# The opening of a linear-attention stage: weights in two transfers, first cast on ScalarE, small vectors first, a bank per turned half, value weights split later

### What is the reference?

```python
def _linear_attention(x, Wq, Wk, Wv, Wo):          # x is already normalised
    Q = _phi((x @ Wq).reshape(b, t, H, DH)).transpose(0, 2, 1, 3)
    K = _phi((x @ Wk).reshape(b, t, H, DH)).transpose(0, 2, 1, 3)   # phi = elu + 1
    V = (x @ Wv).reshape(b, t, H, DV).transpose(0, 2, 1, 3)
    S = jnp.cumsum(jnp.einsum('bhti,bhtj->bhtij', K, V), axis=2)
    z = jnp.cumsum(K, axis=2)
    num = jnp.einsum('bhti,bhtij->bhtj', Q, S)
    den = jnp.maximum(jnp.einsum('bhti,bhti->bht', Q, z), EPS_DEN)[..., None]
    out = (num / den).transpose(0, 2, 1, 3).reshape(b, t, H * DV)
    return out @ Wo
x = x + _linear_attention(_layernorm(x, ln1_g, ln1_b), Wq, Wk, Wv, Wo)
...
# x is (2, 2048, 256) f32, H=16, DH=DV=64. Behind this stage follow a feed-forward
# part, a softmax attention and a mixture of 8 experts.
```

### Which lines change?

The rows of step 0 are both loaded by the sync queue. The key weights come in two transfers of 512 columns each, with a semaphore each; the high part of the first is cast by ScalarE instead of VectorE. The two vectors of the first normalisation are loaded first in ScalarE's queue instead of GpSimd's. The second turned half of step 0 has a bank of its own, so it does not wait for the first to be taken. The first key product waits for each half of the features by itself. GpSimd begins the value weights' split only when the first half of the query weights is split. TensorE runs 34 matmuls of the identity that nobody reads: 18 ahead of the variance, 8 behind it, 8 behind the turns.

```diff
--- before.py
+++ after.py
@@ -201,6 +201,11 @@
         U = bank("upd")
         TURNED = [[TR, TR], [TR, NUM[1]], [TR, TR], NUM]
 
+        def turned_bank(k, g, c):
+
+            return NUM[1] if k == 0 and g == 0 and c else TURNED[k][c]
+
+
         w_ld = sem("w_ld")
         in_ld = [sem("wk_ld"), sem("wq_ld")]
         in_split = [sem("wk_split"), sem("wq_split")]
@@ -210,6 +215,7 @@
         x_first_ld = [sem(f"x_first_ld{i}") for i in range(2)]
         gain_ld = sem("gain_ld")
         made = sem("made")
+        wk_rest_ld = sem("wk_rest_ld")
         set_up = sem("set_up")
         late_ld = sem("late_ld")
         late_split = [sem(f"{n}_split") for n in ("wv", "wf1", "wf2")]
@@ -217,7 +223,7 @@
 
 
         var_ready, rstd_ready, norm_ready, norm_turned, norm_taken = (
-            [sem(f"{n}{k + 1}") for k in range(4)] for n in ("var_ready", "rstd_ready", "norm_ready", "norm_turned", "norm_taken"))
+            [sem(f"{n}{k + 1}") for k in range(3)] for n in ("var_ready", "rstd_ready", "norm_ready", "norm_turned", "norm_taken"))
         keys_turned, keys_taken = sem("keys_turned"), sem("keys_taken")
         k_full, k_exp, k_phi = sem("k_full"), sem("k_exp"), sem("k_phi")
         q_full, q_exp, q_phi = sem("q_full"), sem("q_exp"), sem("q_phi")
@@ -263,9 +269,11 @@
 
         @block.sync
         def _(sp):
-            sp.dma_start(x_norm[:, 0:NT // 2, :], xs[:, 0:NT // 2, :]).then_inc(x_first_ld[0], 16)
-            for i, name in enumerate(("L0_attn_Wk", "L0_attn_Wq")):
-                sp.dma_start(staged(i), by_chunk(a[name])).then_inc(in_ld[i], 16)
+            for i in range(2):
+                sp.dma_start(x_norm[:, 2 * i:2 * i + 2, :], xs[:, 2 * i:2 * i + 2, :]).then_inc(x_first_ld[i], 16)
+            for loaded, cols in ((in_ld[0], slice(0, 512)), (wk_rest_ld, slice(512, 1024))):
+                sp.dma_start(staged(0)[:, :, cols], by_chunk(a["L0_attn_Wk"])[:, :, cols]).then_inc(loaded, 16)
+            sp.dma_start(staged(1), by_chunk(a["L0_attn_Wq"])).then_inc(in_ld[1], 16)
             sp.wait_ge(small_ld, SMALL)
             sp.dma_start(wo[:, :, :], by_chunk(a["L0_attn_Wo"])).then_inc(w_ld, 16)
             for dst, name in ((kw, "L0_ffn_k_w"), (vw, "L0_ffn_v_w")):
@@ -307,9 +315,6 @@
 
         @block.gpsimd
         def _(pool):
-            for dst, name in ((ln1g, "L0_attn_ln1_g"), (ln1b, "L0_attn_ln1_b")):
-                pool.dma_start(dst[:, :], a[name].rearrange("(c p) -> p c", p=P),
-                               allow_slow_non_contiguous=True).then_inc(gain_ld, 16)
             pool.memset(minus_half[:, :], -0.5).then_inc(made, 1)
             pool.wait_ge(made, 1)
             pool.memset(ident[:, :], 0.0).then_inc(made, 1)
@@ -348,6 +353,8 @@
                     pool.dma_start(stage, src[:, rows, :]).then_inc(late_ld, 16)
                     loaded.n += 16
                     pool.wait_ge(late_ld, loaded.n)
+                    if i == 0 and half == 0:
+                        pool.wait_ge(in_split[1], 4)
                     for k in range(2):
                         part = (slice(None), slice(k * 512, k * 512 + 512)) if n == 1 else (slice(2 * k, 2 * k + 2), slice(None))
                         high, low = (w[:, m, rows, :][:, part[0], part[1]] for m in range(2))
@@ -423,9 +430,10 @@
 
                 w = (wk, wq)[i]
                 cols = slice(512 * half, 512 * half + 512)
-                v.wait_ge(in_ld[i], 16)
-                for c in range(DC):
-                    v.tensor_copy(w[:, 0, c, cols], staged(i)[:, c, cols]).then_inc(in_split[i], 1)
+                if i or half:
+                    v.wait_ge(in_ld[1] if i else wk_rest_ld, 16)
+                    for c in range(DC):
+                        v.tensor_copy(w[:, 0, c, cols], staged(i)[:, c, cols]).then_inc(in_split[i], 1)
                 v.wait_ge(in_split[i], 4 * half + 2)
                 for c in range(DC):
                     v.tensor_tensor(w[:, 1, c, cols], staged(i)[:, c, cols], w[:, 0, c, cols],
@@ -727,7 +735,9 @@
 
         @block.scalar
         def _(s):
-            s.dma_start(x_norm[:, NT // 2:NT, :], xs[:, NT // 2:NT, :]).then_inc(x_first_ld[1], 16)
+            for dst, name in ((ln1g, "L0_attn_ln1_g"), (ln1b, "L0_attn_ln1_b")):
+                s.dma_start(dst[:, :], a[name].rearrange("(c p) -> p c", p=P),
+                            allow_slow_non_contiguous=True).then_inc(gain_ld, 16)
             for dst, name in ((ln2g, "L0_attn_ln2_g"), (ln2b, "L0_attn_ln2_b")):
                 s.dma_start(dst[:, :], a[name].rearrange("(c p) -> p c", p=P),
                             allow_slow_non_contiguous=True).then_inc(small_ld, 16)
@@ -736,6 +746,9 @@
             s.dma_start(kb[:, :], a["L0_ffn_k_b"].rearrange("(p o) -> p o", o=1), allow_slow_non_contiguous=True).then_inc(small_ld, 16)
             s.dma_start(own_step[:, :], a["own_step"]).then_inc(small_ld, 16)
             s.dma_start(vb[:, :], a["L0_ffn_v_b"].rearrange("(o n) -> o n", o=1).broadcast_to([P, LAT])).then_inc(small_ld, 16)
+            s.wait_ge(in_ld[0], 16)
+            for c in range(DC):
+                s.activation(wk[:, 0, c, 0:512], staged(0)[:, c, 0:512], ACT.Copy).then_inc(in_split[0], 1)
             s.wait_ge(gain_ld, 32)
             s.activation(first_exp[:, :], ln1g[:, :], ACT.Exp)
 
@@ -743,9 +756,9 @@
 
                 s.wait_ge(norm_turned[k], g * DC + c + 1)
                 if gain is None:
-                    s.activation(dst[:, c, :], TURNED[k][c][:, :], ACT.Copy).then_inc(norm_taken[k], 1)
+                    s.activation(dst[:, c, :], turned_bank(k, g, c)[:, :], ACT.Copy).then_inc(norm_taken[k], 1)
                 else:
-                    s.activation(dst[:, c, :], TURNED[k][c][:, :], ACT.Identity, bias=shift[:, c:c + 1], scale=gain[:, c:c + 1])\
+                    s.activation(dst[:, c, :], turned_bank(k, g, c)[:, :], ACT.Identity, bias=shift[:, c:c + 1], scale=gain[:, c:c + 1])\
                      .then_inc(norm_taken[k], 1)
 
             def exponential(full, done, g, n, use, bank):
@@ -848,9 +861,9 @@
             def turn_norm(k, g, c, src):
                 if k < 3:
                     pe.wait_ge(norm_ready[k], g * NT + NT)
-                if c and TURNED[k][c] is TURNED[k][c - 1]:
+                if c and turned_bank(k, g, c) is turned_bank(k, g, c - 1):
                     pe.wait_ge(norm_taken[k], g * DC + c)
-                turn([src[:, t, c * P:(c + 1) * P] for t in range(NT)], norm_turned[k], TURNED[k][c])
+                turn([src[:, t, c * P:(c + 1) * P] for t in range(NT)], norm_turned[k], turned_bank(k, g, c))
 
             def project(dst, lhs, rhs, full, chunks=DC):
                 for c in range(chunks):
@@ -866,18 +879,16 @@
                     last = pe.matmul(dst, lhs(i, c), rhs(j, c), start=(k == 0), stop=(k == len(products) - 1))
                 last.then_inc(full, 1)
 
-            def pair_projection(w, n, into, full):
+            def pair_projection(w, n, into, full, ready=None, count=0):
                 split_project(into[:, :], lambda i, c: w[:, i, c, n * P:(n + 1) * P],
-                              lambda j, c: feat_parts[:, j, c, :], full)
+                              lambda j, c: feat_parts[:, j, c, :], full, ready, count)
 
             def key_projection(g, n):
-                if n == 0:
-                    pe.wait_ge(feat_split, g * DC + DC)
                 if n == 3 and g >= 2:
                     pe.wait_ge(v2_taken, g - 1)
                 if n >= 4:
                     pe.wait_ge(k_phi, g * PAIRS + n - 3)
-                pair_projection(wk, n, Z[n % 4], k_full)
+                pair_projection(wk, n, Z[n % 4], k_full, feat_split if n == 0 else None, g * DC)
 
             def query_projection(g, n):
                 if n == (0 if g else 2):
@@ -1163,9 +1174,18 @@
                     if j >= FC - 3 and j < FC - 1 and not last:
                         query_projection(g + 1, j - FC + 3)
 
+            def wake(n):
+
+                for _ in range(n):
+                    pe.matmul(U[:, 0:P], ident[:, :], ident[:, :], start=True, stop=True)
+
             pe.wait_ge(made, 3)
-            for c in range(DC):
-                turn_norm(0, 0, c, xn)
+            wake(18)
+            pe.wait_ge(var_ready[0], 1)
+            wake(8)
+            turn_norm(0, 0, 0, xn)
+            turn_norm(0, 0, 1, xn)
+            wake(8)
             for n in range(PAIRS):
                 if n % 4 == 0:
                     pe.wait_ge(in_split[0], n + 4)
```

### Where does the old version spend its time?

How to read it: one execution, slowest core, us unless ns; L and a number is a source line. 1 busy time by engine, 2 the same in 40 slices (tenths; PEclk the granted TensorE clock), 3 DMA queues, 4 the chain that set the end, 5 groups by cost and what they waited for, 6 DMA issues and landing times. The chain is left out here.

```text
span 836.3 us, 13402 instructions; the slowest of 8 cores (833.4 to 836.3 us)
## 1 busy us (share of the span) xinstructions
PE 792.9 (95%) x5282; PEld 561.4 (67%) x5282; DVE 503.0 (60%) x951; ACT 356.6 (43%) x604; POOL 166.2 (20%) x249
## 2 busy tenths in 40 slices
PE   3899999999999999999999897799999999999997
PEld 2688878898878888889889693122222222279997
DVE  5744564554554654664543557768888888376555
ACT  1731144611263512263422221267777777742121
POOL 2452020003020000010300001047888000200001
PEclk9999999999999999999999999599999999999999
DMA  7410000004010000010000011233443111200000
GB/s 192 132 52 27 1 30 23 1 2 9 2 63 20 1 1 2 13 45 1 29 2 1 1 46 55 75 117 89 134 144 92 28 40 26 54 1 1 1 1 26
DMA packets 20733, 32.98 MB, mean 39 GB/s; under 512 B 7633, under 2 KB 13993, under 8 KB 20417
## 3 DMA queue, kind: packets, MB, share of 16 engines
q0 software_dynamic: 4832, 16.46, 7.4%
q1 hardware_dynamic: 14399, 15.31, 6.6%
q10 hardware_dynamic: 1440, 0.36, 0.3%
HBM read 27.43 MB, written 4.57 MB: 38 GB/s over the span
## 5 line engine op out<-in xcount | busy, mean ns | idle before, releaser
L1459 DVE TENSOR_REDUCE tops<-raw 128x1 f32<-128x1024 f32 x128 | 151.8, 1219 | 35.2 <-PE raw L1566 35.1
L1543 ACT ACTIVATE pt<-shifted 128x512 f32<-128x512 f32 x242 | 133.0, 598 | 45.1 <-PE shifted L1596 44.0
L1566 PE MATMUL raw<-ks,qs 72*128 72x512 bf16 x256 | 94.2, 411 | 11.4 <-DVE tops L1459 4.8
L1596 PE MATMUL shifted<-qs,ks 96*128 96x512 bf16 x242 | 93.8, 394 | 0.6 <-ACT pt L1543 0.5
L1596 PEld LDWEIGHTS shifted<-qs,ks 96*128 96x128 bf16 x242 | 23.1, 98 | 94.5 <-ACT pt L1543 71.4
L971 PE MATMUL num_den<-vt,work 128*128 128x65 f32 x512 | 70.6, 262 | 0.0
L1607 PE MATMUL av<-pt,v_all 128*9 128x512 f32 x512 | 67.8, 602 | 0.1
L971 PEld LDWEIGHTS num_den<-vt,work 128*128 128x128 f32 x512 | 67.0, 191 | 0.2
L857 PE MATMUL upd<-wo,work 128*128 128x256 f32 x256 | 58.1, 380 | 0.8 <-ACT work L778 0.8
L857 PEld LDWEIGHTS upd<-wo,work 128*128 128x128 f32 x256 | 47.6, 190 | 8.3 <-issue 1.4
L901 PE MATMUL acc<-wv,feat_parts 128*128 128x512 f32 x192 | 52.5, 409 | 0.0
(11 more groups left out here) (243 smaller groups left out, 1376.8 us busy)
## 6 DMA issues: line engine op xcount, KB each, us to landing
w_in<-in_L_ffn_w POOLq DMA_DIRECT2D x16, 512.0 KB, 5.2
ks<-k_parts SPq DMA_DIRECT2D x12, 288.0 KB
x<-in_x POOLq DMA_DIRECT2D x4, 512.0 KB, 4.5
x<-in_L_attn_Wf POOLq DMA_DIRECT2D x4, 512.0 KB, 4.2
x_norm<-in_x POOLq DMA_DIRECT2D x3, 512.0 KB, 5.2
k_parts<-parts SPq DMA_DIRECT2D x12, 128.0 KB, 2.4
qs<-q_parts SPq DMA_DIRECT2D x15, 72.0 KB
kT<-in_L_attn_Wk SPq DMA_DIRECT2D x1, 1024.0 KB, 10.8
```

The costliest lines, as they stand in the source:

```text
L1459: v.tensor_reduce(tops[:, g % 2, tile, half:half + 1], S1[u % 2][:, :], axis=AX.X, op=ALU.max)\
L1543: s.activation(pt[:, r % (2 * PARTIALS), :], score_bank(r), ACT.Exp, scale=KPH ** -0.5).then_inc(exp_done, 1)
L1566: last = pe.matmul(S1[unit % 2][:, part * 512:(part + 1) * 512], qs[0:STACK, h % KEY_SETS, tile * P:(tile + 1) * P], ks[0:STACK, h % KEY_S ...
L1596: pe.matmul(score_bank(r), ks[0:ROWS, h % KEY_SETS, c * P:(c + 1) * P], qs[0:ROWS, h % KEY_SETS, :], start=True, stop=True).then_inc(shift ...
```

### How long did it take before?

| what | value |
| --- | --- |
| time, median of 3 runs | 839.01 us (838.96 to 840.67) |
| the profiled execution, its time | 838.08 us |
| its span on the slowest core | 836.3 us (cores 833.4 to 836.3) |
| TensorE matmul busy | 792.9 us, 95% of the span |
| VectorE / ScalarE / GpSimd busy | 60% / 43% / 20% |
| window 0 to 11 us: matmul busy, DMA | 0.10 us, 140 GB/s |
| window 11 to 16.6 us: matmul busy, DMA | 2.08 us, 277 GB/s |
| window 21.5 to 38 us: matmul busy | 14.33 us of 16.5 |

### What was predicted before the run?

TensorE was taken to bound the kernel after the opening (busy 49.01 of 50 us). Start 2.3 us and rate 2.1 us make 4.4 us, plus 0.1 us for the overlap: 839.0 - 4.5 = 834.5 us, range 831.8 to 837.8 us.

### Did it help?

The kernel needs nearly the same time, 0.43% less.

The changed kernel takes 836.91 us (median of 9 runs, beside 839.73 us for the kernel before in as many). One execution of the nine (917.41 us) and a few in the experiments ran in a disturbed state and are left out of the ratios, the means and all comparisons. The ratio of the rest is 0.9957, with a 95% interval of 0.9947 to 0.9967: 3.6 us less, between 2.8 and 4.5 us.

A forecast was written before the change was run, and what follows sets the result against it.

The forecast's parts named there:

- The start: First key product: starts near 14.3 us instead of 16.61 us, 2.3 us earlier, through ScalarE's cast and turns without waits.
- The rate: First twelve matmuls of the key product: identity matmuls fill TensorE's idle time ahead, 2.96 us instead of 5.09, gaining 2.1 us.
- The overlap of the two splits: GpSimd's value split beside VectorE's query split: moves to the other query half, 0 to 2 us gained, counted 0.1 us.
- The other side: First value product: stands still for the held-back value split longer than the opening gained, about 841 us; chance of slower 0.04.
- Whatever the opening gains should reach the end.: Behind the opening: nothing waits for a fixed moment, so the opening's gain, forecast at 4.5 us in all, reaches the end.

The follow-up runs named there:

- two more kernels with the same opening: The changed kernel without holding the value weights' split back (ratio 0.9944), and the changed kernel with 16 more identity matmuls in the late wait (ratio 0.9940).

### Why was the prediction right, and where it was off?

The main cause of the measured outcome is that the opening reaches the first scores (the first product of queries with keys) earlier by 4.5 us in the mean of the cores, at 40.36 us instead of 44.85 us, and TensorE, which is busy nearly all the time behind it, hands that on: at the last turn of the stage, 430 us later, 4.4 us are still there. About half of it is idle time of TensorE filled with matmuls that nobody reads, about half is the reordering: with those matmuls taken out of the changed kernel the gain to the first scores was 2.2 us, with them alone in the kernel before it was 2.1 us. The mean spans of the cores over many runs say the same: 837.0 us for the kernel before, 834.7 us without those matmuls, 835.1 us with them alone.

- The start. The forecast was 2.3 us earlier for the first key product, since ScalarE casts the first key weights, the features are split right away and the product starts on half of them. Measured in the mean of eight cores: 13.43 us instead of 15.76 us, 2.3 us. That it fits so well is in part luck: two more kernels with the same opening started at 13.91 and 14.45 us, in one execution each. With the key weights in one transfer and cast on VectorE again, and all else of the change left in, it was 15.17 us, 0.7 to 1.7 us later than in these three, so by the marks as they stand 1.7 of the 2.3 us are theirs, and at the least 0.7. The own bank of the second half, the order of the small vectors, the queue of the rows and the start on half of the features were not taken out one by one, so what each is worth is not shown.
- The rate. The forecast was 2.1 us from the first twelve matmuls. Measured: 3.34 us instead of 5.22 us, 1.9 us. The 3.34 us are 0.4 us more than the twelve that follow take (2.96 us), since the product now waits on the way for the second half of the features. A 512-column matmul took 5.09 / 12 = 0.42 us before, and 0.25 us in the twelve that followed, so the first ran at the lower of TensorE's two levels (1.2 and 2.4 GHz). The granted clock of that stretch of the kernel before doesn't show it, as it reads 1.00:

```profile
16.60:21.60 5.00, 5.00 (x13) 3.94 (x14) 2.51 (x5) 1.23 (x2) 0.00 (x0) 1.00 0.68 214
```

  The durations show it, and so does the record of the run with the key weights as before, where TensorE was idle for 2.64 us ahead of the product and the granted clock was 0.50 behind it. The Trainium skill, "TensorE: Matmul & The Clock Gate", Part 1, has 427 ns for 512 columns at the lower clock and 216 ns at the higher; the trace agrees with the first (0.42 us), and lies above the second (0.25 us). Its section "Seeing it yourself" warns that the recorded clock events have been seen to be unreliable, and this start is such a case.
- The overlap of the two splits. The forecast was that it moves to the other half of the query weights rather than vanish, for about no gain. So it did on core 2, from which it was forecast: VectorE's subtraction of the second half took 2.79 us where it had taken 1.29 us, that of the first half 1.29 us where it had taken 2.66 us. On three of the eight cores it vanished. The wait that was put in for it holds nothing back: without it the kernel took 837.15 us, ratio 0.9944, and in the changed kernel's own trace the value weights' load is what releases GpSimd on every core. The Trainium skill, "SBUF — State Buffer", "Who interferes with whom", says that VectorE and GpSimd share a pair of ports, that casts in a two-port mode and operations with two inputs in SBUF contend for it, and that the one that comes second is blocked; 2.04 us of VectorE's work grew to 4.3 us beside GpSimd's split, which agrees.
- The other side. A wait for the value weights that eats the gain was named as the strongest way to a slower kernel. It came up, but on three of eight cores (2.8, 2.4 and 0.2 us), on those where the weights came last, and behind a gain larger than itself. Its cause was misjudged: the load arrives late (21.1 to 25.1 us), it isn't held back. With that load issued first the waits went, and the kernel was no faster (ratio 0.9972, with first scores 1.0 us later): GpSimd's split then slowed VectorE's second query half on all cores.
- "Whatever the opening gains should reach the end." The forecast gain was 4.5 us; measured by the ratio it is 3.6 us, with 4.5 us at the very edge of the interval, and the slowest core of the profiled execution gained only 1.2 us. In the profiled executions the stretch from the late turn to the end took 360.1 us in the mean before and 360.9 us after. That stretch takes 358.1 to 363.2 us from core to core, and goes with the granted clock: cores with 0.983 took 358.3 us after, those with 0.977 took 362.5 to 363.2 us. Over many runs that difference isn't one of the change: the mean granted clock is 0.9792 in 8 runs of the changed kernel and 0.9793 in 26 of the kernel before. And over many runs the step holds: with the idle wait of the value split left out, which changes nothing, the mean span of a core is 832.5 us (4 runs) beside 837.2 us for the kernel before in the same series (6 runs), 4.7 us less, and the mean of the slowest core 4.1 us less. So no loss behind the opening is shown; the 0.9 us that the ratio of 0.9957 lacks are within its interval.

The predicted 834.5 us started from a median of 839.0 us; in the nine runs beside the changed kernel the kernel before took 839.7 us, and 0.7 us of the 2.4 us between forecast and measurement is that.

### What carries over to other kernels?

Where TensorE begins with idle time that is there anyway, fill it with matmuls that nobody reads, right up to the first real one: 34 of them brought about 2 us here, and with idle stretches of 1.1 to 2.6 us behind them the rate was lost again on three of eight cores. Take the engine that waits for a load out of the chain that others wait for: a cast moved to an idle ScalarE, together with half a transfer, brought the first product 0.7 to 1.7 us forward. Before a wait is put in to keep two engines apart, look at what releases the second one now; here it was a load that came later than the wait.

### What did the runs show of the hardware that was not expected?

- The same idle time of TensorE, 2.46 us at about 470 us of the span, was followed by a fall of the granted clock to half on six of eight cores and by none on the other two, in one execution. Each fall cost 1.7 us (time times one less the granted clock). With the idle time filled, no core of the one execution traced fell. The Trainium skill, "TensorE: Matmul & The Clock Gate", "Why this matters for your kernels", advises against idle gaps of TensorE between bursts of matmuls; the falls here came behind shorter gaps than those it warns of, 1.58, 1.87, 2.46, 2.64 and 2.83 us, and a gap of 1.92, 2.39 or 2.46 us passed without one on other cores.
- The whole loss to the clock in the stretch from 464 to 564 us came in steps of 1.7 us: 13.7, 15.4, 17.1 or 18.8 us, on every core of all eight kernels. Eight cores rarely all have the small one, so the slowest core usually carries a large one, and a gain of a few us in the opening is hard to see in one execution.
- A later arrival of a load can help, up to a point. In the changed kernel the time from the first key product to the first scores was shortest, 25.4 and 25.7 us, on the two cores where the value weights came at 24.7 and 24.3 us, late enough that GpSimd's split hardly met VectorE's. Where they came at 21.1 to 23.4 us it was 26.7 to 27.8 us, since the two splits met. Where they came at 24.9 and 25.1 us there was no meeting either, but TensorE then waited 2.4 and 2.8 us for them, and it was 27.6 and 28.7 us.
